# Typed relational sweeps: two turnings moved between lookup and products, third comparison group moved into its lookup, sorting moved ahead of the next second group

**Profiler page.** The page is one execution under the profiler, slowest core; times in us unless marked ns, Lnnn a source line. Parts: engine busy times, 40 slices in busy tenths (PEclk is TensorE's granted clock), DMA queues, the critical chain, the costliest instruction groups (busy, mean ns, idle before and its releaser), DMA issues. The chain is left out here.

```text
span 6538.9 us, 93788 instructions
## 1 busy us (share of the span) xinstructions
PE 4735.8 (72%) x25732; PEld 2377.5 (36%) x25732; DVE 4160.4 (64%) x5449; ACT 1041.1 (16%) x2570; POOL 4169.5 (64%) x4319
## 2 busy tenths in 40 slices
PE   4686576677765888875888875677777365999996
PEld 2343243344433444433444432222222252333332
DVE  6888875677764777754777752444443785666664
ACT  0000001000002222212222211111111221222221
POOL 5565643777765766636766633777777136777776
PEclk9888787788876888986888875555555585555555
DMA  5454231344433444424444424445454492444443
GB/s 114 113 154 120 82 103 49 80 86 90 87 71 92 112 107 109 112 65 101 110 110 112 111 66 120 119 120 132 127 130 120 117 292 72 111 110 110 111 110 85
DMA packets 813391, 709.50 MB, mean 109 GB/s; under 512 B 327091, under 2 KB 708038, under 8 KB 809036
## 3 DMA queue, kind: packets, MB, share of 16 engines
q1 hardware_dynamic: 370760, 307.07, 18.0%
q0 software_dynamic: 163392, 179.39, 15.0%
q10 hardware_dynamic: 279092, 221.24, 10.3%
HBM read 458.15 MB, written 248.73 MB: 108 GB/s over the span
## 5 line engine op out<-in xcount | busy, mean ns | idle before, releaser
L716 POOL DMA_INDIRECT G<-tab_d,idx x1616 | 1548.8, 958 | 520.5 <-issue 488.1
L998 POOL DMA_INDIRECT G<-tab_d,idx x1152 | 1147.0, 996 | 651.6 <-issue 407.8
L1198 POOL DMA_INDIRECT G<-tab_d,idx x1216 | 1154.2, 949 | 566.1 <-issue 358.3
L1069 DVE TENSOR_SCALAR work<-ps,node_no 125x1024 bf16<-125x1024 int16 x1450 | 974.7, 740 | 345.2 <-PE ps L1014 342.6
L1281 DVE TENSOR_SCALAR work<-ps,node_no 125x1024 bf16<-125x1024 int16 x1250 | 836.1, 742 | 301.3 <-PE ps L1213 282.8
L1213 PE MATMUL ps<-work,PB 125*64 125x512 bf16 x7500 | 883.2, 400 | 0.0
L813 DVE TENSOR_TENSOR work<-ps,work 76x512 f32<-76x512 f32 (+1 forms) x404 | 276.7, 685 | 629.5 <-PE ps L740 597.4
L740 PE MATMUL ps<-ident,G 128*76 128x128 f32 (+1 forms) x1616 | 418.6, 414 | 334.4 <-DMA G<-tab_d,idx 259.5
L1014 PE MATMUL ps<-work,node_tiles 125*64 125x512 bf16 x4950 | 594.3, 405 | 0.0
L1213 PEld LDWEIGHTS ps<-work,PB 125*64 125x64 bf16 x7500 | 433.5, 116 | 441.7 <-issue 91.5
L791 DVE TENSOR_TENSOR_SCAN work<-hold,work,ps 76x512 f32<-76x512 bf16 (+1 forms) x404 | 509.5, 1261 | 41.9 <-PE ps L728 28.9
(11 more groups left out here) (297 smaller groups left out, 4728.3 us busy)
## 6 DMA issues: line engine op xcount, KB each, us to landing
scan_d<-O ACTq DMA_DIRECT2D x505, 256.0 KB
G<-tab_d,idx POOLq DMA_INDIRECT x3984
work<-spread_d SPq DMA_DIRECT2D x404, 152.0 KB
hold<-hold_d SPq DMA_DIRECT2D x404, 128.0 KB
PC<-norm_d SPq DMA_DIRECT2D x68, 512.0 KB
spread_d<-PC ACTq DMA_DIRECT2D x28, 1152.0 KB
msg_d<-G ACTq DMA_DIRECT2D x202, 128.0 KB, 2.3
G<-msg_d SPq DMA_DIRECT2D x101, 256.0 KB, 7.3
```

The source lines that it names most:

```text
L716: g.indirect_dma_start(G[:, u, c, 0:width], None, table, bass.IndirectOffsetOnAxis(ap=idx[:, u // GRP, q:q + 1], axis=0)).then_inc(gathere ...
L998: g.indirect_dma_start(GP[:, slot(u), c, h, :], None, table, bass.IndirectOffsetOnAxis(ap=idx[:, u // 2 % 3, q:q + 1], axis=0)).then_inc(g ...
L1069: ins = v.tensor_scalar(onehot[:, c % OHR, k, :], src_ps.bitcast(I16), node_no[0:NP, n:n + 1], None, ALU.is_equal)
L1198: g.indirect_dma_start(GP[:, slot(u), c, h, :], None, table, bass.IndirectOffsetOnAxis(ap=idx[:, u // 2 % 3, q:q + 1], axis=0)).then_inc(g ...
```

**Timings so far.**

- median of 3 runs: 6535.97 us (6527.93 to 6537.67)
- the profiled execution: 6540.61 us, its span 6538.9 us
- TensorE matmul busy: 4735.8 us (72%)
- VectorE busy: 4160.4 us (64%)
- GpSimd busy: 4169.5 us (64%)
- ScalarE busy: 1041.1 us (16%)
- mean granted TensorE clock: 0.707
- 200 us inside the first typed sweep (2500 to 2700 us): TensorE / VectorE / GpSimd busy: 162.58 / 151.12 / 136.79 us

**Computes.**

```python
def rgcn_conv(x, W, root, b, src, dst, etype):      # R = 4 edge types
    H = jnp.einsum('nd,rde->rne', x, W)
    msg = H[etype, src]
    seg = etype * N_NODES + dst
    deg = jax.ops.segment_sum(jnp.ones((src.shape[0],), x.dtype), seg, num_segments=R * N_NODES)
    norm = jnp.where(deg > 0, 1.0 / jnp.maximum(deg, 1.0), 0.0)
    msg = msg * norm[seg][:, None]
    agg = jax.ops.segment_sum(msg, dst, num_segments=N_NODES)
    return agg + x @ root + b
h = jax.nn.relu(rgcn_conv(x, W1, root1, b1, src, dst, edge_type))
out = rgcn_conv(h, W2, root2, b2, src, dst, edge_type)
```

**Modification.** On TensorE the turnings of the next two fetched blocks now stand between the lookup and the products, and the third behind the products. On VectorE the comparisons of group 2 (the third) are no longer made behind the sorting of the lookup before, but at the start of their own lookup, with groups 3 and 4; ahead of the sorting then stands only group 0 of the next lookup, and group 1 behind it. The products get a semaphore of their own (`applied`), because they are no longer counted in the order of the blocks with the turnings.

```diff
+            def turned_through(i, u):
+
+                return i * len(fetched) + (sent[turned_.num] + slot(u) + 1)
...
-                        gated(g, turned_, through(turned_, i, u + 1 - per))
+                        gated(g, turned_, turned_through(i, u) - len(fetched))
...
                             last = pe.matmul(banks[u % 4][:, :], diag[:, t, :], sorted_[:, t, :], start=t == 0, stop=t == R4 - 1)
-                        last.then_inc(turned_, 1)
+                        last.then_inc(applied, 1)
...
                         if is_look(u):
                             look_up(i, u)
-                            apply_kinds(i, u)
                             for n in range(1, every):
+                                if n == every - 1:
+                                    apply_kinds(i, u)
                                 if left >= n:
                                     ahead(turn, i, u + n)
                         turn_back(i, u)
...
-                        wait_for(v, turned_, through(turned_, i, u + 1 - every))
+                        wait_for(v, applied, group(applied, i, l - 1, 0, 1))
...
-                        wait_for(v, turned_, through(turned_, i, u + 1))
+                        if is_look(u):
+                            wait_for(v, applied, group(applied, i, u // every, 0, 1))
+                        else:
+                            wait_for(v, turned_, turned_through(i, u))
...
                         if is_look(u):
-                            for c in range(OHR, CHUNKS):
+                            for c in range(2, CHUNKS):
                                 match(i, u, c)
                             if left >= every:
-                                for c in range(2):
-                                    ahead(match, i, u + every, c)
+                                ahead(match, i, u + every, 0)
                             sort_kinds(i, u)
                             if left >= every:
-                                ahead(match, i, u + every, 2)
+                                ahead(match, i, u + every, 1)
                         scan(i, u)
...
-                    for c in range(OHR):
+                    for c in range(2):
                         match(0, every - 1, c)
```

More of the change, by code:

```diff
@@ L937, in build @@
         src_in = [sem(f"src_in{j}") for j in range(len(src_rows))]
+        applied = sem("applied")
+        sent[applied.num] = 0
         kinds_at = [sem(f"kinds_at{j}") for j in range(len(src_rows))]
@@ L1354, in sweep_typed @@
             looks = HALF // every
-            add_sent(*((s, HALF) for s in (turned_, scaled, scanned, backt, copied)))
+            add_sent((turned_, HALF - looks), (applied, looks), *((s, HALF) for s in (scaled, scanned, backt, copied)))
             add_sent((split_act, 3), (split_dve, 2), (src_up, looks), (onehot_up, looks * CHUNKS), (looked, looks * (CHUNKS - 1)),
```

**Forecast.** The typed sweeps were taken as bound by a chain between TensorE and VectorE: lookup, sorting, products, four scans with turn-backs, next lookup. Sum: 6536 - 57 (earlier sorting) - 25 (clock) = 6454 us, range 6415 to 6492.

**Effect.** Faster: a run takes 2.5% less time than it did.

The kernel after takes 6370.15 us (median of 4 runs, 6365.07 to 6374.3) against 6536.82 us before: ratio 0.9746, 95% interval 0.9734 to 0.9757. That is 167 us, or 3.3 us for each of the 50 lookups. The profiled execution has a span of 6372.6 us, 166.3 us less than before.

A forecast was written before the change was run, and what follows sets the result against it.

The forecast's parts named there:

- Sorting as the lookup ends: VectorE before the sorting: one group of comparisons moved away lets sorting begin as the lookup ends, about 1.15 us each, some 57 us.
- The comparisons behind the sorting stay hidden: VectorE after the sorting: comparisons of group 1 are hidden by the products, which take at least 3.67 us.
- The turnings: TensorE: the three turnings (1.47 us) were already hidden behind the first scan, so moving two removes nothing directly.
- The clock: TensorE's products: turnings break up the idle stretch, clock falls less often; up to 1.7 us a lookup, counted 0.5, 25 us.
- Something given back: Scan phase: with fewer turnings there, a slow start of the lookup may give back some of the clock's gain.
- The way to be slower: Group 2, made inside its lookup, comes late and starves it by 3.34 us at each of 50, about 6646 us.

**Why the prediction was right in its direction and too small.**

**The main cause.** Half of the gain is TensorE's clock; the rest is mostly a shorter wait for the sorting (54 us) and another way of counting (26 us). Before, TensorE stood idle for 3.84 us between each lookup and its products; its granted clock fell to 0.50 (1.2 GHz) at many lookups, and the eight products of a lookup were slow at 37 of 50 and took 5.37 us on average instead of 3.67. After the change two turnings fill the front of a stretch that is also 1.1 us shorter, 1.55 to 2.09 us of idle time are left, and the products take 3.67 to 3.70 us at all 50 lookups: 268.4 to 183.7 us, 85 us of the 167. With nothing but a filler in that idle time (24 turnings of a constant) the kernel before ran 112 us faster, at 6424.45 us, its products at 183.6 us and its lookups 25 us shorter. The Trainium skill, "TensorE: Matmul & The Clock Gate", Part 1: The HAM clock gate, describes the low clock as the state at rest, from which activity releases the engine; these traces agree, with 0.50 in the products after an idle stretch and 1.00 once it was filled, although at 13 of the 50 lookups before the products ran at full clock after the same idle stretch.

**Sorting as the lookup ends: right.** The prediction said that one group of comparisons taken from in front of the sorting frees about 1.15 us at each lookup, 57 us. The stretch from lookup to products fell from 3.84 to about 2.7 us, 54 us over the 50 lookups (190.6 to 136.9). With VectorE's order changed and the turnings left behind the products, the wait before the products fell by 53.5 us (190.4 to 136.9).

**The comparisons behind the sorting stay hidden: right.** They take 3.37 us beside products of 3.67, and the scan still waits for the products.

**The turnings: right only for their own time.** It was said that moving two turnings removes nothing directly, since the first scan hid them. With the two turnings moved and VectorE's order left as it was, the kernel took 6481.44 us, 29 us less than with nothing of the change but the products' own semaphore (6510.18 us), and 24.5 us of that are products at a better clock (262.8 to 238.3 us). Most of what is left lies between the products and the next lookup (318.4 to 313.7 us in all), and that part shrank as much with VectorE's order changed and the turnings not moved (313.3 us). So their own time gave nothing that can be seen.

**The clock: the step that failed, a term of the sum that was mis-sized.** The prediction named the fall of the clock and its whole price, up to 1.7 us at each lookup, and then counted 0.5 us, 25 us in all. Measured: all of it, 1.7 us, 85 us in all. No row of the kernel before has an idle stretch of 1.7 us in front of the products (the shortest, 2.67 us at the last lookups of the sweeps, were followed by products of 5.37 and 6.75 us), so the rows could not tell how often the clock would still fall. The runs show it: products of 5.26 us on average at 3.84 us of idle time (262.8 / 50, with the old order of work and only the products' own semaphore), 4.8 at 2.7 to 2.8 us, whether turnings went before it or not, and 3.67 at 1.65 to 1.81 us. The length is not all of it: after 2.09 us, at the last lookup of each sweep, the products took 3.67 us in the kernel after and 5.37 us with the turnings alone moved. Each half of the change alone bought a small part, 20 and 24.5 us; both together bought 79.

**Something given back: not against the kernel before, but against the half change.** It was feared that fewer turnings in the scan phase would let the next lookup start slower. The lookups took 883.2 us before and 884.0 after. With VectorE's order changed and the turnings left behind the products, however, they took 866.1 us, so with the turnings moved as well the lookups were 17.9 us longer and the products 58.7 us shorter (242.4 to 183.7). With VectorE's old order the same move left the lookups as they were (876.5 and 877.5 us). These are single traces, and why the lookups differ stays open.

**The counting: the term that the sum left out.** The products' own semaphore was part of the change and does not appear in the prediction's sum. Kept alone it made the kernel 26 us faster (6510.18 us): 106 of 150 scans in the loop began 0.20 us after the one before, and only 22 did so afterwards, and the idle time between scans fell from 21.4 to 4.4 us. The lookups (883.2 to 876.5 us) and the products (268.4 to 262.8) were shorter too.

**The way to be slower: did not happen.** It was feared that the third group of comparisons, now made inside its lookup, would starve it by 3.34 us each time. VectorE was done early and waited 2.03 us for the lookup to end, and the lookups were no longer than before (884.0 and 883.2 us).

The range ended at 6415 us, which leaves room for only a part of these two terms: with the full price of the clock, 6536 - 57 - 85 is 6394, and with the 26 us of the counting 6368, against 6370 measured. That this comes so close is partly luck. The terms overlap, as the products also gained 5.6 us with the counting alone, and some 12 us of the difference between the two traces are in none of them.

Open: the lookups lasted between 858.3 and 884.0 us in all over these kernels, with the same work. They start right behind the scans, where TensorE works and waits by turns and the clock also falls (the granted clock was 0.77 in a stretch of 3 us in which a lookup begins after the change, 0.70 in such a stretch before). Filling the waits there was not tried.

**What to carry to other kernels.**

Price an idle stretch of TensorE with the slow work behind it: here 3.84 us of waiting cost another 1.7 us in the products on average, and a filler that does nothing useful took 112 us off. Work that is hidden elsewhere can be worth moving into such a stretch, although it saves nothing of its own (29 us here with the move alone); look for what idle time is left after the move, and shorten the wait from its other end too. Compare a new order of work with the old one step by step: a semaphore that was added only to count the work in its new order was worth 26 us by itself. And when an operation waits for another engine's result, look at what stands in front of it in its own engine's order: one group of comparisons there cost 1.1 us at each of 50 lookups.

**What had not been expected of the hardware.**

The price of an idle stretch did not grow evenly with its length: in the kernel after, 1.55 to 2.09 us cost the products nothing at any of 50 lookups; with VectorE's order changed alone, 2.67 us cost 0, 1.7 or 3.05 us by the lookup (products of 3.67, 5.37 and 6.72 us). Nor did the length alone decide: with the turnings alone moved, 2.09 us cost 1.7 us at the last lookup of both sweeps. And the way in which a wait is counted is not free: with all four waits standing on a scan, two semaphore instructions ran between most scans and the next one began 0.20 us after the scan before; with another counter and the same work the gap was mostly gone, which was worth 17 us of idle time.
